# One-hot marks of a graph kernel's steps made on GpSimd behind its gathers, instead of on VectorE

**Profiler page.** How to read it: one execution, slowest core, us unless ns; L and a number is a source line. 1 busy time by engine, 2 the same in 40 slices (tenths; PEclk the granted TensorE clock), 3 DMA queues, 4 the chain that set the end, 5 groups by cost and what they waited for, 6 DMA issues and landing times.

```text
span 1665.7 us, 47075 instructions
## 1 busy us (share of the span) xinstructions
PE 1590.3 (95%) x14502; PEld 1507.1 (90%) x14502; DVE 1494.7 (90%) x6587; ACT 1227.9 (74%) x2884; POOL 1021.3 (61%) x1071
## 2 busy tenths in 40 slices
PE   1899999999999999999979999999999999999995
PEld 1799999999999999999969999999999999999995
DVE  6698989999999998999849999999999999999996
ACT  0466666666666666666638888888888888888886
POOL 2677666666666666666536666666666666666661
PEclk9999999999999999999989999999999999999998
DMA  2565555555555555555537777777777777777774
GB/s 51 157 193 177 175 172 173 176 175 175 177 177 176 176 170 176 174 176 176 165 121 229 240 241 239 239 240 242 240 242 240 243 240 242 236 245 240 241 241 136
DMA packets 215908, 330.93 MB, mean 199 GB/s; under 512 B 30030, under 2 KB 198224, under 8 KB 215847
## 3 DMA queue, kind: packets, MB, share of 16 engines
q1 hardware_dynamic: 181671, 259.50, 47.1%
q0 software_dynamic: 34176, 70.80, 15.9%
HBM read 227.17 MB, written 103.02 MB: 198 GB/s over the span
## 4 chain that ended last, share of the span: by engine, by line
PE 90%; DMA 2%; POOL 2%; DVE 2%; issue 2%; SPq 1%; ACT 0%; DVEq 0%; POOLq 0%
PE ps_z L592 20%; PE ps_u L566 16%; PE ps_z L602 15%; PE ps_x L547 10%; PE ps_e L555 7%; PE ps_g L539 7%; PE ps_e L577 7%; PE ps_e L556 7%; PE ps_e L574 2%; POOL gathered L453 2%; DMA x_in<-in_x_dram 1%; DMA gathered<-h_dram,edge_idx 1%; DVE packed L895 0%; DVE found L890 0%; ACT y_out L751 0%
## 5 line engine op out<-in xcount | busy, mean ns | idle before, releaser
L453 POOL DMA_INDIRECT gathered<-in_x_dram,edge_idx x524 | 514.2, 981 | 295.5 <-issue 136.8
L453 POOL DMA_INDIRECT gathered<-h_dram,edge_idx x524 | 495.2, 945 | 308.0 <-PE ps_g L539 152.2
L592 PE MATMUL ps_z<-wp,act_t 128*128 128x128 f32 x3144 | 438.1, 276 | 0.5 <-ACT act_t L729 0.3
L592 PEld LDWEIGHTS ps_z<-wp,act_t 128*128 128x128 f32 x3144 | 393.8, 192 | 1.3 <-ACT act_t L729 1.1
L566 PE MATMUL ps_u<-x_part,wl_part 128*128 128x384 f32 x1572 | 369.1, 370 | 5.5 <-DVE x_part L1047 3.7
L602 PE MATMUL ps_z<-msg_part,onehot 128*128 128x128 bf16 x4716 | 349.2, 219 | 3.7 <-DVE msg_part L1067 3.7
L751 ACT ACTIVATE y_out<-y_sum,shift,rinv 128x128 f32<-128x128 f32 x786 | 343.9, 493 | 0.9 <-DVE shift L1126 0.9
L602 PEld LDWEIGHTS ps_z<-msg_part,onehot 128*128 128x128 bf16 x4716 | 308.2, 98 | 11.0 <-DVE onehot L1055 4.4
L566 PEld LDWEIGHTS ps_u<-x_part,wl_part 128*128 128x128 f32 x1572 | 283.0, 189 | 20.5 <-DVE x_part L1047 4.5
L1047 DVE TENSOR_TENSOR x_part<-ps_x,x_part 128x384 fp32r<-128x384 f32 x524 | 264.3, 546 | 7.6 <-ACT x_part L711 7.6
L711 ACT ACTIVATE x_part<-ps_x 128x384 fp32r<-128x384 f32 x524 | 227.9, 493 | 27.7 <-PE ps_x L547 27.5
(11 more groups left out here) (127 smaller groups left out, 2071.9 us busy)
## 6 DMA issues: line engine op xcount, KB each, us to landing
x_in<-in_x_dram SPq DMA_DIRECT2D x131, 384.0 KB
h_dram<-y_out SPq DMA_DIRECT2D x131, 384.0 KB, 2.5
x_in<-h_dram SPq DMA_DIRECT2D x131, 384.0 KB, 4.7
res_in<-in_x_dram SPq DMA_DIRECT2D x131, 384.0 KB
out_dram<-y_out SPq DMA_DIRECT2D x131, 384.0 KB, 3.0
gathered<-in_x_dram,edge_idx POOLq DMA_INDIRECT x524
gathered<-h_dram,edge_idx POOLq DMA_INDIRECT x524
all_src_i<-in_src_dram SPq DMA_DIRECT2D x1, 488.3 KB
```

The costliest lines, as they stand in the source:

```text
L453: nc.gpsimd.indirect_dma_start(out=gathered[:, slot, k, :], out_offset=None, in_=IN[L.n], in_offset=bass.IndirectOffsetOnAxis(ap=edge_idx[ ...
L592: nc.tensor.matmul(ps_z[0:PN, s, t * C:(t + 1) * C], act_t[:, slot, at:at + PN], wp[:, n, :], start=(t == 0), stop=False)
```

**Starting point.**

| what | value |
|---|---|
| median of 3 runs | 1667.66 us |
| the profiled execution | 1667.57 us, its span 1665.7 us |
| PE busy | 1590.3 us, 95% of the span |
| PEld busy | 1507.1 us, 90% |
| DVE busy | 1494.7 us, 90% |
| ACT busy | 1227.9 us, 74% |
| POOL busy | 1021.3 us, 61% |
| DVE L1055, the marks | 524 of 128x384, 176.6 us, 337 ns each |
| POOL L453, the gathers | 524 and 524, 514.2 and 495.2 us, 981 and 945 ns each |
| chain that ended last | PE 90%, DMA 2%, POOL 2%, DVE 2%, issue 2% |

**Task.**

```python
def edgeconv(x, src, dst, wa, ba, g, be, rm, rv, wb, bb):
    x_i = x[dst]
    x_j = x[src]
    m = concatenate([x_i, x_j - x_i], axis=-1)
    m = relu(m @ wa.T + ba)
    m = (m - rm) * (g * rsqrt(rv + 1e-5)) + be
    m = m @ wb.T + bb
    return segment_sum(m, dst, num_segments=x.shape[0])

h = edgeconv(x, src, dst, ...layer 1)
h = relu(h)
h = h / maximum(norm(h, axis=-1, keepdims=True), 1e-12)
h = edgeconv(h, src, dst, ...layer 2)
out = layernorm(x + h)
```

**Patch.** VectorE's `place` (the copy of two positions) and its two `mark` calls go. GpSimd makes the marks of step i - 2 behind the gathers of step i, straight from `edge_loc`; those of steps 0 and 1 stand behind the gathers of step 1, and those of the last two steps at the end of a layer. A mark waits for the edge sums of two steps before (`z1_ps`), which the copy waited for till now. TensorE's waits stay as they were.

```diff
+                pool.wait_ge(consts_made, 2)
+
+                def mark(i, slot):
+
+                    if i >= 2:
+                        pool.wait_ge(L["z1_ps"], i - 1)
+                    for h in range(HALVES):
+                        nc.gpsimd.tensor_scalar(onehot[:, slot, h, :], node_iota[:].rearrange("p t q -> p (t q)"),
+                                                edge_loc[:, HALVES * i + h:HALVES * i + h + 1], None,
+                                                ALU.is_equal).then_inc(L["onehot_made"], 1)
+
                 for i in range(STEPS):
                     if L.n == 0 and i % SET_STEPS == 0:
                         pool.wait_ge(index_made, 4 * (i // SET_STEPS) + 4)
                     gather(i, i % 2)
+                    if i == 1:
+                        mark(0, 0)
+                        mark(1, 1)
+                    elif i >= 4:
+                        mark(i - 2, i % 2)
                     if L.n == 0 and i in (8, 10, 12):
                         load_windows(i // 2 - 2)
+                mark(STEPS - 2, (STEPS - 2) % 2)
+                mark(STEPS - 1, (STEPS - 1) % 2)
...
-                def place(i, slot):
-
-                    if exists(i, 2):
-                        dve.wait_ge(L["z1_ps"], i - 1)
-                    V.tensor_copy(loc_now[:, slot, :], edge_loc[:, bass.ds(i * 2, 2)]).then_inc(L["loc_made"], 1)
-
...
                 def messages(i, slot):
 
-
-                    def mark(h):
-                        V.tensor_scalar(onehot[:, slot, h, :], node_iota[:].rearrange("p t q -> p (t q)"),
-                                        loc_now[:, slot, h:h + 1], None, ALU.is_equal).then_inc(L["onehot_made"], 1)
-
-                    dve.wait_ge(L["loc_made"], i + 1)
                     dve.wait_ge(L["mh_made"], i + 1)
                     V.tensor_tensor(msg_rest[:, slot, :], ps_e[:, 2 * C:4 * C], msg_part[:, slot, 0, :],
                                     ALU.subtract).then_inc(L["mrest_made"], 1)
-                    mark(0)
                     dve.wait_ge(L["mrest_made"], i + 1)
                     V.tensor_copy(msg_part[:, slot, 1, :], msg_rest[:, slot, :]).then_inc(L["mmid_made"], 1)
-                    mark(1)
                     dve.wait_ge(L["mmid_made"], i + 1)
```

More of the change, by code:

```diff
@@ L154, in gnn_kernel @@
         res_in = sb("res_in", [PN, 2, HALVES, TILES * C])
-        loc_now = sb("loc_now", [128, 2, HALVES])
         gathered = sb("gathered", [128, 2, 4, C])
@@ L244, in layer @@
                     "xt_ps", "gt_ps", "u_ps", "pre_ps", "mout_ps", "z0_ps", "z1_ps",
-                    "xl_made", "loc_made", "onehot_made", "mout_made",
+                    "xl_made", "onehot_made", "mout_made",
                     "mrest_made", "mmid_made", "stats_made", "sums_begun", "sums_min", "var_made",
@@ L1141, in step @@
                             inverse_root(i - 1, 1 - slot)
-                        place(i + 1, 1 - slot)
                         if exists(i, 1):
@@ L1160, in _ @@
                 turn(1, 1)
-                place(0, 0)
                 messages(0, 0)
```

**Predicted.** TensorE was taken to bound both layers before; with the marks, GpSimd would set the pace at 4.96 + 1.4 = 6.36 us a step, 262 x 0.38 = 100 us more, 1767 us in all; predicted 1765 us, range 1664 to 1895 us.

**Effect.** Run time went up by 28.0%.

The changed kernel took 2135.61 us, the median of 4 runs (2127.82 to 2140.59), against 1668.08 us before: 1.280 times as long (95% interval 1.2755 to 1.2839), 467.5 us more. The profiled execution took 2137.48 us, its span is 2135.7 us.

The account below looks back on a forecast made before the run.

Parts of the forecast that it names:

- TensorE bounds both layers before, and VectorE's relief buys next to nothing: Both layers: TensorE busy 100.00 of 100 us; taking about 0.8 us a step off VectorE wins at most a few us.
- Whether the marks fit behind the gathers decides, and 1.02 us of the step are free: GpSimd's step: four gathers take 4.96 of 5.98 us; two marks fit if one takes at most 0.51 us.
- A mark costs an estimated 0.7 us, half again as much as writing 384 numbers: GpSimd's marks: two take 1.4 us, making the step 6.36 us, 0.38 us longer.
- the upper end of the range: Whole kernel: 1895 us, if a mark on GpSimd takes about 0.94 us.
- Nothing else gets longer, and both layers' steps are alike: Both layers, unstated: all 262 steps were charged the same 0.38 us, with four gathers kept at 4.96 us.
- The latency of marks behind the gathers does no harm by itself: End of a step's gathers: products with the marks start 1.4 us later, so latency alone would do no harm.

**Why the prediction was wrong.**

The main cause: GpSimd's queue was nearly full with four gathers of 1.25 us a step (0.94 to 0.95 us and 0.30 us of issue), and the two marks that were put behind them cost 1.33 us each there, against 337 ns on VectorE. The prediction had taken a mark to cost 0.7 us. The step of the second layer grew from 5.98 us, TensorE's pace, to 4.98 + 2.60 = 7.58 us, GpSimd's. Over both layers 692.5 us of marks came into that queue, and only about 276 us of idle time were there to take them. With the same marks made on GpSimd into a tile that nobody reads, and the used ones left on VectorE, the kernel took 2134.3 us, against 2135.6 us for the change: the load on GpSimd, with what it does to its neighbours' lengths, makes the whole loss, and no product has to wait for a mark.

Step by step:

- **TensorE bounds both layers before, and VectorE's relief buys next to nothing: right.** With the marks left out on both engines the kernel took 1670.3 us, ratio 1.001 (1.000 to 1.002). VectorE was busy 52 us less, 0.2 us a step and not the 0.8 us that the prediction gave to the marks and the copy; the marks lay between the instructions of a chain, and without them most of their time goes into waits for the one before.
- **Whether the marks fit behind the gathers decides, and 1.02 us of the step are free: right.** GpSimd's wait for TensorE was 284.7 us before, 1.09 us a step, and is 1.9 us now. With one of the two marks on GpSimd the kernel took 1839.0 us in one run.
- **A mark costs an estimated 0.7 us, half again as much as writing 384 numbers: this step failed.** It costs 1.23 us where VectorE hardly works beside it (four in a row took 4.92 us at the start of each layer, the line of the first layer below) and 1.33 us on average. The estimate carried the price of an index generator, which only writes, over to arithmetic with a scalar: 0.73 ns a column against (1232 - 590) / 256 = 2.5 ns a column, from the shortest marks of 384 and of 128 columns, with 0.27 us fixed. Even the upper end of the range took a mark to be 0.94 us. With 1.23 us for a mark, four gathers of 1.24 us and two marks are 4.96 + 2.46 = 7.42 us a step, 1.44 us more than TensorE's 5.98 us, and the time would be 1668 + 262 x 1.44 = 2045 us. So this one term is 280 of the 370 us between the 1765 us that were predicted and the 2135.6 us.
- **Nothing else gets longer, and both layers' steps are alike: this was assumed and is wrong by some 90 us, the rest of the way to 2135.6 us.** The marks are 0.1 us longer on average than at their shortest (524 x (1.329 - 1.232) = 51 us), and the gathers 50.6 us longer in all, 38.0 us of it in the first layer; the end behind GpSimd's last instruction is some 9 us shorter. Of the gathers' growth in the second layer next to nothing is a loss: a gather right behind a mark counts 1.04 us with a gap of 0.17 us, another one 0.95 us with a gap of 0.30 us. Both marks and gathers are longer beside some of VectorE's instructions. In the first layer 85 gathers start while VectorE's `y_out` runs and take 1.47 us on average (58 gathers and 1.07 us before). Timeline of the changed kernel in the first layer:

```profile
48.80 4.92 POOL L464 TENSOR_SCALAR onehot<-node_iota,edge_loc 128x384 bf16<-128x384 f16 x4
...
307.43 0.96 DVE L1122 TENSOR_TENSOR y_out<-z_relu,rinv 128x768 f32<-128x768 f32 x1
307.52 1.77 POOL L452 DMA_INDIRECT gathered<-in_x_dram,edge_idx  x1 [0.17 <-issue]
...
500.33 2.71 POOL L464 TENSOR_SCALAR onehot<-node_iota,edge_loc 128x384 bf16<-128x384 f16 x2
...
500.70 0.96 DVE L1077 CUSTOM_DVE_ANT_0 squares<-z_relu 128x128 f32<-128x128 f32 x1
```

The gather that starts 0.09 us behind VectorE's `y_out` takes 1.77 us instead of 0.95 us, and the sum of squares that meets the marks takes 0.96 us instead of 0.28 us; on VectorE that sets no pace, as the chain that ended last has next to nothing of it. The Trainium skill, SBUF — State Buffer, section "Who interferes with whom", says that a VectorE instruction with two SBUF inputs contends with a GpSimd instruction that reads SBUF, and that the ports they share are locked for one of them at a time. The gather agrees with that: it is 0.8 us longer, and `y_out` had 0.87 us to go. The sum of squares, both of whose inputs are `z_relu`, was held up too, though it ended 0.15 us before the mark that it met. No run took this contention away by itself, so its share is read from the traces and not isolated.

- **The latency of marks behind the gathers does no harm by itself: the reason given fell with the price, and the conclusion held as far as it was tested.** The prediction saw 1.4 us between the end of a step's gathers and the products that need the marks. Two marks of 0.7 us fit in there, two of 1.23 us do not, and TensorE waited 386.1 us for marks in the changed kernel. But with the marks ahead of the gathers the kernel still took 2096.5 us in one run: TensorE then waited for gathered rows, and 33.9 of the 39 us that came back are shorter gathers and marks. What this place would cost in a queue that is not full, no run shows.

A third of the columns in each mark (0.66 us on average instead of 1.33 us) brought the kernel to 1787.1 us, 1.071 times the kernel before. The cost follows the sum of GpSimd's queue at all three loads that were tried. A third of the columns, one mark of two, and both marks are 339, 373 and 692 us of marks, which is 63, 97 and 416 us more than the 276 us of idle time that the change used up. The kernels were 117, 171 and 468 us slower, each 52 to 74 us above that; the gathers, which grew by 32, 56 and 51 us, are the larger part of it.

**What to carry to other kernels.**

Before work is moved to an engine with idle time, divide its free time in one step by the operation's price on that engine, and take the price from a row of the same kind of instruction there; where there is none, a small run that measures it is worth more than any estimate from another kind. On GpSimd a copy or an index row is no guide to arithmetic with a scalar, which was 2.4 times as long as the copy. If the engine that is relieved was not the limit, as here with TensorE at 100 of 100 us, there is next to nothing to win, and a move that fills the other engine loses.

**What the runs showed of the hardware.**

- GpSimd's operation of a tensor with a scalar on 384 columns: 1274 ns median, for comparison and multiply, float16 and float32 alike; 1185 ns with a constant; a converting copy 526 ns. The Trainium skill, GPSIMD Engine Reference, section "4.1 Engine selection", says of GpSimd that "1-input is roughly line-rate". The Trainium skill, GPSIMD Engine Reference, section "1. Specifications", gives GpSimd a clock of 1.2 GHz; by that, as an estimate, the copy's 526 ns are 1.6 cycles a column with the fixed part in it, which is near that rate. The marks' 2.5 ns a column are by the same estimate 3.0 cycles and do not agree, and the measurement decides.
- Marks on both engines hinder each other: in the kernel in which both engines make all the marks, VectorE's took 452 ns on average instead of 337 ns (537 ns where they start while GpSimd makes one, 310 ns where GpSimd is idle), and GpSimd's 1357 ns against 1232 ns at the shortest.
- A gather hinders VectorE's marks as well: in the kernel before, those that start within one took 367 ns on average, those beside an idle GpSimd 308 ns. In the kernel with one of two marks on GpSimd, the VectorE mark of 0.66 us ran beside a gather until its last 0.1 us.
- The granted TensorE clock of the whole span was 0.972 in the changed kernel, against 0.992 before, and 0.97 and 1.00 in the two stretches in which TensorE idles a fifth of the time. TensorE is 4% of the chain that ended last, and it waited for GpSimd for 386.1 us, so the clock was not what set the time.
